# A decoder layer on eight cores: all five instruction orders rewritten by hand, and 23 zero products spread over other places

## The chip, the cores and the metric

The kernel runs as one program on the 8 cores of one Trainium2 chip. Every core does the same work on its own 4 of the 32 batch elements, and no core waits for another. The metric is the device time of the slowest core, in microseconds. Each run also gives the span of every core, from its first to its last instruction, and the clock that TensorE was granted (1.00 is 2.4 GHz, 0.5 is 1.2 GHz).

The engines are called PE (TensorE), ACT (ScalarE), DVE (VectorE), POOL (GpSimd) and SP (SyncE, which here only issues transfers).

## The reference

The input x is (32, 128, 128), and a context of the same shape comes with it. Three blocks follow each other, each on a layer norm of x and added to x:

```python
x = x + attention(layernorm(x))     # 8 heads of 64; inside: y = LN(o @ W_out + b) * gamma + beta, then (y + xn) / sqrt(2)
x = x + cross(layernorm(x), ctx)    # linear attention: phi(a) = (elu(a) + 1) ** 5, causal decay, divided by the sum of scores
x = x + ffn(layernorm(x))           # bit_linear 128 -> 512, depthwise conv of 3 taps, silu, bit_linear 512 -> 128
```

bit_linear quantizes its input per row to 8 bits (`round(x * 127 / absmax)`) and its weights to -1, 0, 1 times their mean magnitude.

## The kernel before

**Tiling.** Each core holds 4 batch elements of 128 rows (b = 0 to 3), with rows or channels on the 128 partitions. The projections for q and k work on pairs of batch elements (pr = 0, 1), in four banks per pair (i = which two of the four chunks, w = 0 for q and 1 for k). Attention works on 8 units k = 2b + s, each with 4 heads in one PSUM bank.

**Split products.** Products that need float32 accuracy are made from halves of float32r. ScalarE rounds an operand to its high part (`high_wqk`, `split_xt`, `split_wv`, `split_wf`, `split_xqt` on ScalarE). VectorE or GpSimd subtracts it to get the low part (`split_wqk`, `split_xt`, `split_wv`, `split_wf`, `split_xqt` there). TensorE multiplies high by high, low by high and high by low (`project_qk_hi`, `project_qk_lo`, `project_v`, `up_hi`, `up_lo`).

**The stages.** In front: layer norm (`stats1`, `aggr1`, `rstd1_of`, `norm1`), transposes, projections and their drains (`drain_qk`). Attention per unit: `scores`, `maxima` (a row maximum), `transpose_maxima`, `negmax`, `spread`, `subtract_maxima`, `exp`, `values`, `invert`, `divide`, `transpose_o`, `drain_ot`, `project_out`. Then the norm inside it (`stats_y`, `aggr_y`, `scale_y`), `residual1`, and the second norm (`stats2`, `aggr2`, `norm2`), each with an `rstd_of(i, b)` on GpSimd. The cross attention per b: `transpose_xh2`, `relu_c`, `square_c`, `fourth_c`, `exp_c`, `fifth_c`, `min_c`, `ctx_scores`, `decayed`, `ctx_values`, `den_inv`, `residual2`. The feed-forward part: `stats3`, `centre`, `absmax`, `step1`, `round1`, `quant1`, `transpose_xq`, `split_xqt`, `up_hi`, `up_lo`, `silu`, `absmax2`, `step2`, `round2`, `transpose_h`, `drain_ht`, `down`, `final`. Weight work with slack lies between: `scale_w2`, `round_w2`, `unround_w2` (the second weight matrix on VectorE), `fold` and `split_wf` (the first one times the convolution taps), `ctx_base`, `ctx_fifth`, `ctx_min`.

**What sets the order.** Each engine runs its own stream in the order in which the calls stand at the end of its block: there is no scheduler. Waits on semaphores stand inside the functions. An instruction behind a waiting one waits too.

**Zero products.** `keep_clock(n)` issues n products of a zero tile into the bank po. They compute nothing that is used. 34 stand in front of everything on TensorE, 6 behind the first transposes, 23 between `project_out(3, 1)` and `ctx_values(3)`, and 2 ahead of `down(3)`.

Of the kernel before, what the change touches and what calls it, by code (L numbers as in the profile page):

```python
# [51 lines left out]
def build_program():  # L52
# [36 lines left out]
    with stack:  # L89
# [282 lines left out]
        def _(act):  # L372
# [134 lines left out]
            exp(0)  # L507
            ctx_square()
            ctx_fourth()
            drain_qk(1, 0, 1)  # L510
            drain_qk(1, 1, 0)
            ctx_exp()
            exp(1)
            exp(2)
            split_wf(0)
            exp(3)
            split_wf(1)
            drain_ot(1)
            split_wf(2)
            drain_v(2)  # L520
            exp(4)
            split_convb()
            exp(5)
            drain_ot(3)
            drain_v(3)
            exp(6)
            relu_c(0)
            square_c(0)
            fourth_c(0)
            exp(7)  # L530
            exp_c(0)
            drain_ot(6)
            relu_c(1)
            square_c(1)
            fourth_c(1)
# [10 lines left out]
            square_c(3)  # L546
            round1(1)
            fourth_c(3)
            exp_c(3)
            split_xqt(1)  # L550
            centre(2)
            silu(0, 0)
            round1(2)
# [13 lines left out]
            drain_ht(3, 1)  # L567

        @block.vector
        def _(dve):  # L570
# [247 lines left out]
            norm1(0)  # L818
            split_wqk(0)
            split_wqk(1)  # L820
            split_xt(0)
            split_wqk(2)
            split_wqk(3)
            drain_qk(0, 0, 0)
            stats1(1)
            aggr1(1)
            drain_qk(0, 1, 1)
            norm1(1)
            maxima(0)
            maxima(1)  # L830
            split_xt(1)
# [5 lines left out]
            drain_qk(1, 0, 0)  # L837
# [21 lines left out]
            scale_y(0)  # L859
            scale_w2()  # L860
            invert(3)
            divide(3)
            drain_ot(2)
            maxima(6)
            residual1(0)
            maxima(7)
            invert(4)
            stats2(0)
            divide(4)
            aggr2(0)  # L870
            ctx_min()
# [60 lines left out]
            stats3(2)
            fifth_c(3)
            aggr3(2)
            min_c(3)
# [21 lines left out]
            step2_inv(1)
            unround_w2()
# [13 lines left out]
            drain_ht(3, 0)  # L972
# [4 lines left out]
        def _(pool):  # L977
# [173 lines left out]
        def _(pe):  # L1151
# [408 lines left out]
```

How the kernel before makes its waits and increments, by code:

```python
        @block.sync  # L339
        def _(sp):
            sp.dma_start(xin[:, 0:PAIR, :], x_d[:, 0:PAIR, :]).then_inc(x_in[0], 16)
            sp.dma_start(ident[:, :], ident_d).then_inc(ident_in, 16)
            sp.dma_start(cols[:, :, :], cols_d).then_inc(cols_in, 16)
            sp.wait_ge(wqk_in[0], 16)
            sp.dma_start(wv_raw[:, :], wv_d).then_inc(wv_in, 16)
            sp.dma_start(xin[:, PAIR:NB, :], x_d[:, PAIR:NB, :]).then_inc(x_in[1], 16)
            sp.wait_ge(wqk_in[1], 16)
# [8 lines left out]
            sp.dma_start(bout[:, :], bout_d.to_broadcast([3, D])).then_inc(bout_in, 16)  # L357
            sp.dma_start(low_rows[:, :], low_rows_d).then_inc(bout_in, 16)
            sp.dma_start(rows[:, :, :].rearrange("p r d -> p (r d)"),
                         rows_d.to_broadcast([P, 2 * D])).then_inc(rows_in, 16)
            sp.dma_start(conv[:, :, :].rearrange("p t h -> p (t h)"),
                         conv_d.to_broadcast([P, TAPS * HID])).then_inc(conv_in, 16)
            sp.dma_start(convb[:, :], convb_d).then_inc(convb_in, 16)
            sp.dma_start(decay[:, :], decay_d).then_inc(decay_in, 16)
            sp.dma_start(ctxv[:, :, 0:D], ctx_d.rearrange("b s d -> s b d")).then_inc(ctxv_in, 16)
            for b in range(NB):
                sp.wait_ge(xo_ok, b + 1)
                sp.dma_start(out_d[b], xo[:, b, :]).then_inc(stored, 16)
            sp.wait_ge(stored, 16 * NB)
```

## Time and profile before

| | |
|---|---|
| median of 3 runs | 67.49 us (67.24 to 67.59) |
| the profiled execution | 67.58 us |
| its slowest core | core 6, span 66.0 us |
| spans of the cores 0 to 7 | 64.7, 65.4, 65.8, 64.1, 64.2, 65.3, 66.0, 64.7 us |
| mean granted clock | 0.996 or more on seven cores, 0.973 on core 6 |
| busy on core 6 | PE 58.6 us, DVE 49.9, ACT 35.6, POOL 33.9 |

The time of an execution contains what lies before the first and behind the last instruction, so it is longer than the span: here 67.58 against 66.0. Times in rows are from the start of the core's own span. A busy PE is one that has a product under way; zero products count as busy.

### The profile page before, as it was taken

How to read it: one execution, taken by the hardware profiler on the slowest of the kernel's cores; microseconds unless marked ns; L12 is line 12 of the kernel's file. 1: busy time of each engine (PE TensorE's matmuls, PEld its weight loads, DVE VectorE, ACT ScalarE, POOL GpSimd, SP SyncE). 2: the span in 40 equal slices, each digit the busy share in tenths (PEclk: the TensorE clock that was granted, in tenths of full speed). 3: DMA queues.
4: the chain of work that ended last, by engine and by line, in shares of the span. 5: the costliest groups of instructions: out<-in, count | busy, mean ns of one | idle time of the engine just before them, and what ended most of it. 6: DMA issues, size and time to landing. Idle time of an engine off the chain costs nothing.

```text
span 66.0 us, 1454 instructions; the slowest of 8 cores (64.1 to 66.0 us)
## 1 busy us (share of the span) xinstructions
PE 58.6 (89%) x457; PEld 48.9 (74%) x457; DVE 49.9 (76%) x176; ACT 35.6 (54%) x86; POOL 33.9 (51%) x66
## 2 busy tenths in 40 slices
PE   0999988899999996996899599999999999999950
PEld 0678878687997785884795499778667778799820
DVE  2344697796769578699999793699998678888960
ACT  0731936089939679080304740087257985488720
POOL 4804595440745999999559530336673716411100
PEclk9999999999999999999999975799999999999999
DMA  0595459899984000000000000000000000000022
GB/s 0 174 227 150 133 86 148 256 239 119 150 319 144 4 5 0 0 0 10 0 0 0 0 0 0 0 0 10 5 0 0 0 0 0 5 0 10 0 79 79
DMA packets 3688, 3.88 MB, mean 59 GB/s; under 512 B 475, under 2 KB 2782, under 8 KB 3680
## 3 DMA queue, kind: packets, MB, share of 16 engines
q1 hardware_dynamic: 3392, 3.26, 21.3%
q10 hardware_dynamic: 288, 0.52, 3.8%
q8 instruction: 4, 0.07, 0.4%
q14 instruction: 4, 0.03, 0.2%
HBM read 3.52 MB, written 0.26 MB: 57 GB/s over the span
## 4 chain that ended last, share of the span: by engine, by line
PE 55%; DVE 24%; DMA 8%; issue 5%; ACT 3%; ACTq 1%; DVEq 0%
DMA wqk_raw<-wqk 8%; PE po L1273 7%; PE st_bank L1235 4%; PE ox L1311 4%; DVE rmax L647 4%; DVE wqk_lo L582 3%; PE work L1369 2%; PE work L1374 2%; PE work L1368 2%; DVE w_a L634 2%; DVE x L699 2%; PE pm L1311 2%; ACT hqt L490 2%; PE ox L1187 2%; PE st_bank L1368 2%
## 5 line engine op out<-in xcount | busy, mean ns | idle before, releaser
L993 POOL TENSOR_TENSOR rstd<-mv,half_pow 128x1 f32<-128x1 f32 x12 | 7.2, 600 | 11.0 <-DVE mv L706 5.5
L1156 PE MATMUL po<-zeros 128*128 128x256 bf16 x65 | 9.7, 301 | 1.8 <-DVE ones_f L572 1.8
L1273 PE MATMUL po<-v,probs 128*128 128x65 f32 x64 | 9.2, 291 | 0.0
L1156 PEld LDWEIGHTS po<-zeros 128*128 128x128 bf16 x65 | 6.9, 108 | 3.1 <-issue 1.7
L1273 PEld LDWEIGHTS po<-v,probs 128*128 128x128 f32 x64 | 8.6, 209 | 0.3
L647 DVE TRANSPOSE_TENSOR_REDUCE rmax<-st_bank 128x16 f32<-128x512 f32 x8 | 5.5, 702 | 1.6 <-PE st_bank L1235 1.6
L415 ACT ACTIVATE probs<-st_bank 128x512 f32<-128x512 f32 x8 | 4.7, 590 | 2.1 <-PE st_bank L1255 2.1
L422 ACT ACTIVATE ot<-ox,cols_sb 128x128 f32<-128x128 f32 x6 | 1.9, 364 | 6.1 <-PE ox L1289 6.1
L1235 PE MATMUL st_bank<-qt,kt 64*128 64x128 f32 x64 | 4.9, 287 | 0.2 <-DVE kt L609 0.2
L1235 PEld LDWEIGHTS st_bank<-qt,kt 64*128 64x128 f32 x64 | 4.0, 187 | 1.0 <-issue 0.7
L1311 PE MATMUL ox<-wout_sb,ot 128*128 128x128 f32 x24 | 4.4, 332 | 0.0
L411 ACT ACTIVATE v<-work 128x512 f32<-128x512 f32 x4 | 2.3, 594 | 3.6 <-PE work L1217 3.6
L1289 PE MATMUL ox<-ident,o_sb 128*128 128x128 f32 x16 | 3.2, 282 | 1.1 <-DVE ot L675 1.1
L1031 POOL TENSOR_TENSOR wf<-w_m,conv_sb 128x512 f32<-128x512 f32 x3 | 3.8, 1268 | 0.6 <-DMA conv_sb<-conv 0.6
L1311 PEld LDWEIGHTS ox<-wout_sb,ot 128*128 128x128 f32 x24 | 3.8, 238 | 0.0
L1035 POOL TENSOR_TENSOR wf_lo<-wf,wf_hi 128x512 fp32r<-128x512 f32 x3 | 3.8, 1263 | 0.0
L668 DVE TENSOR_TENSOR o_sb<-po,rden 128x256 f32<-128x256 f32 x8 | 3.3, 411 | 0.1
L1289 PEld LDWEIGHTS ox<-ident,o_sb 128*128 128x128 f32 x16 | 1.9, 148 | 1.8 <-DVE o_sb L668 1.5
L778 DVE TENSOR_REDUCE am<-hs 128x1 f32<-128x512 f32 (+1 forms) x5 | 2.9, 572 | 0.4 <-ACT hs L480 0.2
L1088 POOL TENSOR_TENSOR am_a<-am_c,wmean 128x1 f32<-128x1 f32 x4 | 0.9, 233 | 4.2 <-DVE am_c L783 2.6
L381 ACT ACTIVATE wqk_hi<-wqk_raw 128x256 fp32r<-128x256 f32 x4 | 1.4, 408 | 2.7 <-DMA wqk_raw<-wqk 2.7
L989 POOL TENSOR_TENSOR rstd<-mv,half_pow 128x2 f32<-128x2 f32 x2 | 1.4, 717 | 2.8 <-DVE mv L592 2.8
(234 smaller groups left out, 172.3 us busy)
## 6 DMA issues: line engine op xcount, KB each, us to landing
conv_sb<-conv SPq DMA_DIRECT2D x1, 768.0 KB, 9.8
wqk_raw<-wqk ACTq DMA_DIRECT2D x2, 256.0 KB, 4.3
xin<-x SPq DMA_DIRECT2D x2, 128.0 KB, 3.4
wv_raw<-wv SPq DMA_DIRECT2D x1, 256.0 KB, 3.2
w_raw<-w1t SPq DMA_DIRECT2D x1, 256.0 KB, 4.7
w_raw<-w2t SPq DMA_DIRECT2D x1, 256.0 KB, 4.7
ctxt_sb<-ctxt SPq DMA_DIRECT2D x1, 256.0 KB, 6.4
wout_sb<-wout SPq DMA_DIRECT2D x1, 256.0 KB, 6.5
```

The lines of the kernel that those rows point to most:

```text
L415: nc.scalar.activation(probs[k][:, :], unit_bank(k)[:, :], ACT.Exp, scale=DH ** -0.5)\
L647: nc.vector.tensor_reduce(rmax[:, b, BLK * s:BLK * s + KU], unit_bank(k)[:, :].rearrange("p (n i) -> p n i", i=BLK), AX.X, ALU.max, apply_ ...
L668: nc.vector.tensor_tensor(o_sb[:, b, HU * s:HU * s + HU, :], po[:, 0:HU * DE].rearrange("p (h e) -> p h e", e=DE)[:, :, 0:DH], rden[:, k, ...
L778: nc.vector.tensor_reduce(am2[:, b + part:b + part + 1], hs[:, b, cut], AX.X, ALU.max, apply_absolute_value=True)._wait_ge(hs_ok, b + part ...
L993: nc.gpsimd.tensor_tensor(rstd[:, i, b:b + 1], mv[:, i, b, 1:2], half_pow[:, 0:1], ALU.pow)\
L1031: nc.gpsimd.tensor_tensor(wf[:, t, :], w1_m[:, :], conv[:, t, :], ALU.mult)\
L1035: nc.gpsimd.tensor_tensor(wf_lo[:, t, :], wf[:, t, :], wf_hi[:, t, :].bitcast(F32), ALU.subtract)\
L1156: mm(po[:, 0:2 * P], zeros[:, 0:P], zeros[:, :], start=True, stop=True)
L1235: ins = mm(unit_bank(2 * b + s)[:, h * S:(h + 1) * S], kt[rows_s, h, tok], qt[rows_s, h, tok], start=(h == 0), stop=False, skip_group_chec ...
L1273: ins = mm(po[:, h * DE:(h + 1) * DE], probs[k][:, h * S:(h + 1) * S], v[:, b, HU * s + h, :], start=True, stop=True)
L1289: ins = nc.tensor.transpose(ox[:, c * S:(c + 1) * S], o_sb[:, b, 2 * c:2 * c + 2, :].rearrange("p h d -> p (h d)"), ident[:, :])
L1311: ins = mm(py, ot[:, b, c, :], wout[:, c, :], start=False, stop=(c == NCH - 1))
```

## The change

The calls that set the order of the five streams are rewritten on PE, DVE, ACT and POOL. SP's stream stays as it is. No function is changed. Three pieces of work go to another engine: `split_wqk(3)` from DVE to POOL, the drains `drain_qk(0, 0, 0)` and `drain_qk(1, 0, 0)` from DVE to ACT with `drain_qk(0, 0, 1)` going the other way, and `quant1(0)` from POOL to DVE. The two halves of the last `drain_ht` change places between ACT and DVE. Of the zero products, the 34 and the 6 in front stay. The other 25 become 23, in nine places from within `project_out(3)` to ahead of `up_hi(0, 0)`; there are none behind that.

The diff, cut to single lines of each stream (of the orders, the rows below tell more):

```diff
@@ scalar
             high_wqk(2)
+            split_xt(0)
             high_wqk(3)
-            split_xt(0)
+            drain_qk(0, 0, 0)
             split_wv()
-            warm_table()
-            drain_qk(0, 0, 1)
...
+            warm_table()
...
-            drain_ht(3, 1)
+            drain_ht(3, 0)
@@ tensor
             project_out(3, 0)
+            keep_clock(1)
             project_out(3, 1)
+            keep_clock(3)
+            eps_c(2)
             transpose_xh2(2)
-            keep_clock(6)
+            keep_clock(2)
             ctx_scores(1)
...
             transpose_xh2(3)
+            keep_clock(3)
             up_hi(0, 0)
+            ctx_scores(3)
             transpose_xq(1)
             up_lo(0, 0)
-            ctx_scores(3)
-            keep_clock(4)
             ctx_values(3)
...
             down(2)
-            keep_clock(2)
             down(3)
```

**In front, VectorE.** Between the normalized first pair (xh) and the drains of q and k. Before:

```order
L598 TENSOR_SCALAR xh<-xin,mv,rstd 128x128 x2
L582 TENSOR_TENSOR wqk_lo<-wqk_raw,wqk_hi 128x256 x2
L602 TENSOR_TENSOR xt_lo<-work0,xt_hi 128x256
L582 TENSOR_TENSOR wqk_lo<-wqk_raw,wqk_hi 128x256 x2
L609 TENSOR_TENSOR qt<-st_bank2,cols_sb 128x2x256
L588 BN_STATS st<-xin 128x6 x2
L592 BN_AGGR mv<-st 128x2 x2
L609 TENSOR_TENSOR kt<-work1,cols_sb 128x2x256
L598 TENSOR_SCALAR xh<-xin,mv,rstd 128x128 x2
```

And now:

```order
L583 TENSOR_TENSOR wqk_lo<-wqk_raw,wqk_hi 128x256 x3
L603 TENSOR_TENSOR xt_lo<-work0,xt_hi 128x256
L589 BN_STATS st<-xin 128x6 x2
L593 BN_AGGR mv<-st 128x2 x2
L610 TENSOR_TENSOR kt<-po,cols_sb 128x2x256
L599 TENSOR_SCALAR xh<-xin,mv,rstd 128x128 x2
L610 TENSOR_TENSOR kt<-work1,cols_sb 128x2x256
```

Three of the four subtractions are left and stand ahead of xt_lo. The first drain is that of k from po, and the second pair is normalized (xh) ahead of the last drain.

**In the middle, VectorE.** From the scaled output norm of batch element 0 (yt) to the maxima of its last two units. Before:

```order
L691 SCALAR_TENSOR_TENSOR yt<-ox,mv,gamma_c 128x128
L634 TENSOR_SCALAR w2_a<-w2_raw,wscale 128x512
L663 RECIPROCAL rden<-po 128x4
L668 TENSOR_TENSOR o_sb<-po,rden 128x256
L675 TENSOR_TENSOR ot<-ox,cols_sb 128x256
L647 TENSOR_REDUCE rmax<-st_bank0 128x16
L699 SCALAR_TENSOR_TENSOR x1<-yt,rstd,xr 128x128
L647 TENSOR_REDUCE rmax<-st_bank1 128x16
```

And now:

```order
L692 SCALAR_TENSOR_TENSOR yt<-ox,mv,gamma_c 128x128
L664 RECIPROCAL rden<-po 128x4
L676 TENSOR_TENSOR ot<-ox,cols_sb 128x256
L669 TENSOR_TENSOR o_sb<-po,rden 128x256
L635 TENSOR_SCALAR w2_a<-w2_raw,wscale 128x512
L700 SCALAR_TENSOR_TENSOR x1<-yt,rstd,xr 128x128
L648 TENSOR_REDUCE rmax<-st_bank0 128x16
L704 BN_STATS st<-x1 128x6
L664 RECIPROCAL rden<-po 128x4
L707 BN_AGGR mv<-st 128x2
L669 TENSOR_TENSOR o_sb<-po,rden 128x256
L648 TENSOR_REDUCE rmax<-st_bank1 128x16
```

The scaling of w2 (w2_a, `scale_w2`) stands behind the drain of ot and the division (o_sb), and `residual1(0)` (x1) ahead of both maxima, with `divide(4)` ahead of the second.

**In the middle, GpSimd.** From the folded weights (wf) to the last piece of the bias (convb_hl). Before:

```order
L1031 TENSOR_TENSOR wf<-w1_m,conv_sb 128x512 x2
L1092 TENSOR_TENSOR ck_2<-ck_2,ck_t 128x512
L1035 TENSOR_TENSOR wf_lo<-wf,wf_hi 128x512 x2
L1024 TENSOR_TENSOR xr<-xr,beta_c 128x256
L993 TENSOR_TENSOR rstd<-mv,half_pow 128x1
L1060 TENSOR_SCALAR convb_hi<-convb_hi,low_rows 2x512
L1035 TENSOR_TENSOR wf_lo<-wf,wf_hi 128x512
L993 TENSOR_TENSOR rstd<-mv,half_pow 128x1 x2
L1064 TENSOR_TENSOR convb_hl<-convb_sb,convb_hi 2x512
```

And now:

```order
L1035 TENSOR_TENSOR wf_lo<-wf,wf_hi 128x512
L1024 TENSOR_TENSOR xr<-xr,beta_c 128x256 x2
L1092 TENSOR_TENSOR ck_2<-ck_2,ck_t 128x512
L993 TENSOR_TENSOR rstd<-mv,half_pow 128x1
L1035 TENSOR_TENSOR wf_lo<-wf,wf_hi 128x512 x2
L993 TENSOR_TENSOR rstd<-mv,half_pow 128x1 x2
L1060 TENSOR_SCALAR convb_hi<-convb_hi,low_rows 2x512
L1064 TENSOR_TENSOR convb_hl<-convb_sb,convb_hi 2x512
```

Two of the three wf_lo stand behind the first rstd of the output norm, one behind the other, and both add_beta (xr) ahead of it. Further down on VectorE, `round_w2` moves from ahead of the second `step2_inv` to between `norm2(3)` and `split_xqt(0)`.

## Rows read from the trace of the kernel before

**Rows 1.** The page of core 6: an engine's busy time, share, instructions.
```profile
PE 58.6 (89%) x457; PEld 48.9 (74%) x457; DVE 49.9 (76%) x176; ACT 35.6 (54%) x86; POOL 33.9 (51%) x66
```

**Rows 2.** The list of cores: span and mean granted clock.
```profile
core 2: 65.8 us, clock 0.999
...
core 6: 66.0 us, clock 0.973
```

**Rows 3.** Timeline of PE on core 2 in front: start, duration, work, [idle before].
```profile
1.74 6.69 PE L1156 MATMUL po<-zeros 128*128 128x256 bf16 x34 [1.74 <-DVE ones_f L572]
...
9.12 0.39 PE L1187 MATMUL st_bank<-xt_hi,wqk_hi 128*128 128x256 f32 x1
...
11.44 0.35 PE L1187 MATMUL ox<-xt_hi,wqk_hi 128*128 128x256 f32 x1 [0.41 <-DVE wqk_lo L582]
...
13.72 0.72 PE L1235 MATMUL st_bank<-qt,kt 64*128 64x128 f32 x8 [0.23 <-DVE kt L609]
...
14.56 0.48 PE L1215 MATMUL work<-wv_hi,xt_hi 128*128 128x512 f32 x1
```

**Rows 4.** Windows of core 6: PE, PEld, DVE, ACT, POOL busy, PEclk, DMA.
```profile
38.60:45.00 6.40, 6.20 (x39) 5.71 (x39) 4.66 (x22) 1.77 (x7) 1.65 (x3) 0.73 0.01 3
```

**Rows 5.** Timeline of PE on core 6, the zero products in front.
```profile
1.75 5.20 PE L1156 MATMUL po<-zeros 128*128 128x256 bf16 x34 [1.75 <-DVE ones_f L572]
```

**Rows 6.** Instructions by tile, wqk_lo on core 6: shortest, median, longest in ns.
```profile
L582 DVE TENSOR_TENSOR wqk_lo<-wqk_raw,wqk_hi x4: 415/416/1539, 6.4 to 8.4; 128x256 fp32r<-128x256 f32 x4
```

**Rows 7.** Timeline of POOL on core 2.
```profile
14.67 0.74 POOL L1017 TENSOR_TENSOR xr<-xr,xin 128x256 f32<-128x256 f32 x1
...
27.52 2.48 POOL L1035 TENSOR_TENSOR wf_lo<-wf,wf_hi 128x512 fp32r<-128x512 f32 x2
...
32.04 1.26 POOL L1035 TENSOR_TENSOR wf_lo<-wf,wf_hi 128x512 fp32r<-128x512 f32 x1
...
36.41 1.26 POOL L1064 TENSOR_TENSOR convb_hl<-convb_sb,convb_hi 2x512 fp32r<-2x512 f32 x1
```

**Rows 8.** Timeline of DVE on core 2.
```profile
29.58 1.39 DVE L634 TENSOR_SCALAR w_a<-w_raw,wscale 128x512 f32<-128x512 f32 x1
...
32.40 1.06 DVE L699 SCALAR_TENSOR_TENSOR x<-yt,rstd,xr 128x128 f32<-128x128 f32 x1
...
36.40 1.35 DVE L710 TENSOR_SCALAR xh<-x,mv,rstd 128x128 f32<-128x128 f32 x1
...
38.34 0.33 DVE L699 SCALAR_TENSOR_TENSOR x<-yt,rstd,xr 128x128 f32<-128x128 f32 x1
...
48.61 0.28 DVE L772 TENSOR_TENSOR xqt_lo<-work,xqt_hi 128x128 fp32r<-128x128 f32 x1
...
56.03 0.51 DVE L638 TENSOR_SCALAR w_a<-w_a 128x512 f32<-128x512 f32 x1
```

**Rows 9.** Timeline of PE on core 2, the middle and the end.
```profile
32.00 0.41 PE L1289 MATMUL ox<-ident,o_sb 128*128 128x128 f32 x2 [0.60 <-DVE ot L675]
...
34.79 1.08 PE L1273 MATMUL po<-v,probs 128*128 128x65 f32 x8
...
37.80 0.33 PE L1330 MATMUL work<-ident,xh 128*128 128x128 f32 x1 [0.53 <-DVE xh L710]
...
38.56 0.41 PE L1289 MATMUL ox<-ident,o_sb 128*128 128x128 f32 x2 [0.42 <-DVE ot L675]
...
49.03 0.47 PE L1366 MATMUL work<-convb_hl,ones_r 128*128 128x512 f32 x1
...
52.59 0.47 PE L1366 MATMUL work<-convb_hl,ones_r 128*128 128x512 f32 x1
...
63.09 0.38 PE L1393 MATMUL st_bank<-w_t,hqt 128*128 128x128 bf16 x4
```

**Rows 10.** The page's groups on core 6: busy, mean ns, idle before.
```profile
L647 DVE TRANSPOSE_TENSOR_REDUCE rmax<-st_bank 128x16 f32<-128x512 f32 x8 | 5.5, 702 | 1.6 <-PE st_bank L1235 1.6
```

More of the change, by code:

```diff
@@ L507, in _ @@
             exp(0)
+            exp(1)
+            drain_qk(1, 0, 1)
+            drain_qk(1, 0, 0)
             ctx_square()
             ctx_fourth()
-            drain_qk(1, 0, 1)
+            drain_v(2)
+            exp(2)
             drain_qk(1, 1, 0)
-            ctx_exp()
[L513 to L521, printed above, removed]
+            exp(3)
+            split_wf(0)
+            drain_ot(1)
+            split_wf(1)
+            split_wf(2)
+            exp(4)
+            ctx_exp()
             split_convb()
+            drain_ot(3)
             exp(5)
-            drain_ot(3)
             drain_v(3)
@@ L546, in _ @@
             square_c(3)
+            exp_c(3)
+            fourth_c(3)
             round1(1)
-            fourth_c(3)
-            exp_c(3)
+            centre(2)
             split_xqt(1)
-            centre(2)
+            round1(2)
             silu(0, 0)
-            round1(2)
             centre(3)
@@ L859, in _ @@
             scale_y(0)
+            invert(3)
+            drain_ot(2)
+            divide(3)
             scale_w2()
-            invert(3)
-            divide(3)
-            drain_ot(2)
+            residual1(0)
             maxima(6)
-            residual1(0)
+            stats2(0)
+            invert(4)
+            aggr2(0)
+            divide(4)
             maxima(7)
[L867 to L871, printed above, removed]
             stats_y(1)
-            negmax(3)
             aggr_y(1)
             scale_y(1)
+            invert(5)
+            negmax(3)
+            norm2(0)
             spread(3)
-            invert(5)
-            norm2(0)
             divide(5)
@@ L881, in _ @@
             residual1(1)
+            ctx_min()
             drain_ot(5)
             stats2(1)
+            invert(6)
             aggr2(1)
-            invert(6)
+            divide(6)
             fifth_c(0)
-            divide(6)
+            stats_y(2)
             min_c(0)
-            stats_y(2)
             aggr_y(2)
-            norm2(1)
             scale_y(2)
             invert(7)
+            norm2(1)
             decayed(0)
@@ L912, in _ @@
             decayed(1)
+            residual1(3)
             step1(0)
-            residual1(3)
             fifth_c(2)
@@ L920, in _ @@
             residual2(1)
+            quant1(0)
             stats3(1)
@@ L924, in _ @@
             norm2(3)
+            round_w2()
+            den_inv(2)
             split_xqt(0)
             absmax(1)
-            den_inv(2)
+            residual2(2)
             absmax_r(1)
+            stats3(2)
             step1(1)
-            residual2(2)
+            aggr3(2)
+            fifth_c(3)
+            min_c(3)
             quant1(1)
[L932 to L935, printed above, removed]
             absmax(2)
+            absmax_r(2)
+            step1(2)
             decayed(3)
             split_xqt(1)
-            absmax_r(2)
+            quant1(2)
             den_inv(3)
-            step1(2)
             residual2(3)
@@ L1104, in _ @@
             bout_low(1)
-            scale_rows()
             bout_rest(1)
             fold(0)
+            scale_rows()
+            fold(1)
             bout_pieces()
-            fold(1)
             fold(2)
+            split_wf(0)
+            add_beta(0)
+            add_beta(1)
             ctx_fifth()
-            split_wf(0)
+            rstd_of(1, 0)
             split_wf(1)
-            add_beta(0)
-            rstd_of(1, 0)
-            mask_convb()
             split_wf(2)
@@ L1119, in _ @@
             rstd_of(1, 1)
+            mask_convb()
             split_convb()
-            add_beta(1)
             rstd_of(2, 1)
```

69 lines of the change are left out of this document (33 added, 36 removed).

## The prediction, made before the changed kernel ran

> **What bounds the kernel now.** I read the list of cores first, then the page, then the timelines of TensorE, VectorE and GpSimd side by side, mostly on core 2, whose clock never fell in the middle. TensorE is busy for 89% of the span [rows 1], so the order of its work and its waits set the end. Two cores end last, for different reasons [rows 2]. Core 2 starts late: its 34 zero products last 6.69 us against 5.20 on core 6, and its first projection starts at 9.12 [rows 3, 5]. Core 6 starts early, but between 38.6 and 45.0 its granted clock averages 0.73 where core 2 kept 1.00, that is, for part of that stretch it had 1.2 and not 2.4 GHz [rows 4]. Without that fall it would have ended about 1.5 us sooner, since core 2 goes from its output projection at that place to the context scores in 1.96 us and core 6 took 3.48 (my reading of both timelines). So I follow core 2: 65.8 us of span, and the profiled execution took 67.58, that is 1.55 more than the slowest core's 66.03. The median of the runs is 67.49, 0.09 below the profiled execution, so the two can be used for one another.
>
> TensorE's waits on core 2 are few and nearly all end on VectorE. They are 0.41 for wqk_lo and 0.23 for the kt drain in front [rows 3], then 0.60, 0.53 and 0.42 between 31 and 39 us [rows 9]. Behind these stand VectorE instructions that last much longer than their like. One of four wqk_lo subtractions takes 1.54 us, the others 0.42, beside GpSimd's wv_lo [rows 6]. The scaling of w2 takes 1.39, residual1(0) 1.06 and norm2(0) 1.35, where residual1(1) takes 0.33 [rows 8]. Each overlaps a large GpSimd instruction and ends 0.1 to 0.3 after one ends: residual1(0) at 33.46 after wf_lo at 33.30, norm2(0) at 37.75 after convb_hl at 37.67 [rows 7]. The w2 scaling is the worse kind: it is asked for during the pair of wf_lo that ends at 30.00 [rows 7], and ends only at 30.97, so the GpSimd instruction behind them (add_beta, 0.71) went ahead of it too.
>
> So a VectorE instruction with its operands in SBUF stands still beside a large GpSimd one, by these rows, and the price is one GpSimd instruction (norm2) or two (w2). I keep both as bounds. The Trainium skill ("SBUF — State Buffer", who interferes with whom) says the same as an exclusive lock on a shared port pair, where the second to issue fully blocks until the first is done; by that rule one GpSimd instruction would be the whole price, and of w2's 1.39 us only 0.85 would be explained.
>
> **The change, part by part.**
>
> *Front.* VectorE loses the fourth wqk_lo and the first qt drain, GpSimd and ScalarE get them. On GpSimd the subtraction is 128x256 like add_x, 0.74 [rows 7]. It needs wqk_hi(3), which ScalarE now makes behind xt_hi, at about 9.4 on core 2, so wqk_lo(3) is there at about 10.2. A bank takes TensorE 0.71 us on this timeline (six products at 0.12), so it wants wqk_lo(3) two banks and a third later, at 9.12 + 1.42 + 0.24 = 10.8. The wait goes, and the four banks end at 9.12 + 2.84 = 11.95 instead of about 12.7. TensorE then needs the transposes of the second pair, whose chain is GpSimd's wqk_lo(3), scale_xh, rstd (to about 11.3) and VectorE's norm1 (0.6): 12.0, just in time. The transposes (0.25) fill the wait for the kt drain. Scores take 0.6 + 0.6, so project_v(0) starts at about 13.5 instead of 14.56 [rows 3]: **-1.1**. wv_lo moves behind rstd, to about 12.8, and is still early. The exponential's warm-up is moved behind the first exponentials, a 0.2 us ScalarE instruction beside other work: 0. If the landing of x's second pair or of w1 and w2 is late, up to 0.4 of this is given back.
>
> *From there to 30 us* the same products follow each other in another order, and TensorE hardly waits. GpSimd's chain starts with w1_m, 1.1 us sooner, unless the convolution weights are not there (on core 6 they land at about 21). I count 0 here.
>
> *drain_ot(2) ahead of scale_w2.* transpose_o(3) waited 0.60 at 32.00 [rows 9] because the drain stood behind the 1.39 us scaling [rows 8]. Now the drain comes first. The wait goes: **-0.6**, and transpose_o(3) stands at 30.3.
>
> *residual1(0) ahead of maxima(6), and GpSimd's wf_lo(1) and (2) behind rstd(1,0).* Counting GpSimd from w1_m at 21.05: three folds, one wf_lo and ctx_fifth at 1.26 to 1.28 each, gamma, beta and bout 1.1, both add_beta 1.4, gives 29.9, so rstd(1,0) is there at about 30.5. residual1(0) waits for just that, and wf_lo(1) starts at that same moment. It stands still for 1.26 and ends at about 31.95. Behind it on VectorE are maxima(6) (0.70 [rows 10]), stats2, invert(4), aggr2 (0.4 together) and divide(4) (about 0.4), to 33.45, and values(5) on TensorE waits for divide(4). TensorE is done with values(4) and project_out(1) at 32.5, so it idles for 1.0 us, and values(5) starts at 33.5 instead of 34.79 [rows 9]: **+0.4** against the -1.7 so far. This is the term I trust least. At best residual1(0) slips in ahead of wf_lo(1) and the wait is nearly nothing (-1.0 more); at worst it stands behind both wf_lo, 1.25 more, and values(5) starts where it did.
>
> *norm2(0) ahead of spread(3).* It meets mask_convb (0.68) rather than convb_hl. I take half of a wait: submax(3) is not the place of a gain, but transpose_xh2(0), at 37.80 now [rows 9], comes at about 36.3. residual1(1) then stands in convb_hl and pushes ctx_min and drain_ot(5), so project_out(2) waits 0.5; norm2(1) ahead of decayed(0) costs 0.2. At project_out(3) the gain is about 1.2: **+0.1**.
>
> *quant1(0) from GpSimd to VectorE, round_w2 into the stretch before split_xqt(0).* There VectorE is full and up_hi(0) starts 0.14 after split_xqt(0) ends [rows 8, 9]. quant1 adds 0.2, round_w2 0.5 [rows 8]: **+0.7**. The three zero products now ahead of up_hi(0) lie in that wait. up_hi(0) stands at 48.5 instead of 49.03.
>
> *ctx_scores(3) ahead of transpose_xq(1), four zero products less.* From up_hi(0) to up_hi(1) it is 3.56 us now [rows 9]. Without the zeros (0.44) it is 3.1, if xq(1) and xqt_lo(1) are ready at 3.1 too; by VectorE's row of instructions they are so at 3.1. **-0.5**. From there TensorE runs without a wait, as now. silu(0) comes 0.6 later behind round1(2), which nothing waits for until 5 us later.
>
> *The tail.* ScalarE takes the first half of the last drain, VectorE the second. down(3) starts at 63.09, 0.15 behind ScalarE's drain [rows 9]; the two zero products stand in that wait. **-0.1**.
>
> Sum: -1.1 - 0.6 + 0.4 + 0.1 + 0.7 - 0.5 - 0.1 = -1.1, so 64.7 of span on a core like core 2. Core 6, without a fall of the clock, is held by its late convolution weights to about the same. With 1.55 added: 66.25. I go to **66.4**, since on cores with late landings part of the front's gain is given back.
>
> **The rivals.**
>
> *A. The clock falls again.* Core 6 idled 0.54 and 0.42 before its fall. My sum puts 1.0 us of idle into one place and another 0.5 some 5 us later; the 23 zero products all stand behind project_out(3), too late for both. If it falls on a core like core 2, the price is core 6's 1.5: 64.7 + 1.5 + 1.55 = 67.75, which is about no change; on an earlier core, 67.0. For it: the single gap is longer than either of core 6's. Against: the waits of 0.60 and 0.42 go, and on seven of eight cores nothing fell.
>
> *B. Both wf_lo go ahead of residual1(0)* (the other side). Then values(5) starts at about 34.75 after 2.25 us of idle, 1.25 of the sum is gone (65.95 of span, 67.5), and after such an idle time the clock falls: +1.5, **69.0**. It decides when rstd(1,0) ends after VectorE asks, and GpSimd has no wait between its two wf_lo. For it: w2's 1.39. Against: the 1.54 subtraction and norm2(0) got in between two GpSimd instructions.
>
> *C. VectorE gets in first.* If VectorE asks for residual1(0) in the gap before wf_lo(1), GpSimd waits 0.3 instead. The +0.4 becomes -0.6: 63.7 + 1.55 = 65.3. For it: add_x in front took 0.91 and not 0.74, behind the subtraction. Against: the semaphore must reach VectorE before GpSimd starts its next instruction. The Trainium skill ("SBUF — State Buffer", who interferes with whom) gives the pair to whichever starts first, which would make this a race; the trace of before shows no case that VectorE won by a hair.
>
> *D. The front's gain is eaten by landings.* All cores then wait for w1, w2, the context or the convolution weights: 67.3, no change.
>
> **How the numbers follow.** The forecast has 0.47 (66.0 to 66.9), A 0.2, B 0.13, C 0.1, D 0.1. What can be told from no change is about 0.5%, that is 67.15 to 67.83. Faster is the forecast, C and a third of A with part of D: 0.66. Same is the rest of A and D: 0.18. Slower is B and a little of A: 0.16. The range from 65.3 to 68.0 leaves out B's full price.
>
> **What would show it.** Right: no wait for wqk_lo, kt or the drain of o at 32; project_v(0) 4.4 after the first projection instead of 5.4; a residual1(0) of over 1.2 us and a TensorE wait of about 1 us at values(5); w2's scaling at 0.45; up_hi(1) 3.1 behind up_hi(0). Wrong: a granted clock under 0.9 on any core from 31 to 45 us, a residual1(0) of 2.5 us, or waits for landings before 20 us on the slowest core.

## The result, and the profile after

The changed kernel takes 71.0 us (median of four; three of them 70.41 to 71.34) against 67.48 for the kernel before in the same minutes. The ratio is 1.050 [1.040, 1.059]: slower, where 66.4 and "faster" were predicted. The rival that came true is B, both wf_lo ahead of residual1(0), and it cost more than B's 69.0. Of the five orders four are new; SP's is as it was.

The list of cores comes first again [rows 2]. Core 5 alone kept its clock in the middle; core 7 ends last. The profiled run took 71.34 us, 1.6 more than core 7's span.

```profile
core 2: 66.1 us, clock 0.974
...
core 5: 66.9 us, clock 0.993
...
core 7: 69.7 us, clock 0.925
```

The middle, on core 5: DVE first, then POOL, then PE (start, duration, engine, line, work, [idle before <- what ended it]). L635 is the scaling of w2, L700 is residual1, L1035 is wf_lo, L1273 are the products of values.

```profile
31.55 0.48 DVE L635 TENSOR_SCALAR w_a<-w_raw,wscale 128x512 f32<-128x512 f32 x1
32.10 2.57 DVE L700 SCALAR_TENSOR_TENSOR x<-yt,rstd,xr 128x128 f32<-128x128 f32 x1
34.59 0.70 DVE L648 TRANSPOSE_TENSOR_REDUCE rmax<-st_bank 128x16 f32<-128x512 f32 x1
```

```profile
31.52 0.55 POOL L993 TENSOR_TENSOR rstd<-mv,half_pow 128x1 f32<-128x1 f32 x1
32.04 2.48 POOL L1035 TENSOR_TENSOR wf_lo<-wf,wf_hi 128x512 fp32r<-128x512 f32 x2
```

```profile
36.16 1.08 PE L1273 MATMUL po<-v,probs 128*128 128x65 f32 x8 [1.89 <-DVE o_sb L669]
...
41.00 0.22 PE L1308 MATMUL ox<-bout_b,ones_b 128*128 128x128 bf16 x1 [0.61 <-DVE ot L676]
```

Three things stand out. The scaling of w2 takes 0.48 us where it took 1.39 [rows 8]. residual1(0) asks at 32.10, just as the rstd it needs is there and the first wf_lo starts, and ends at 34.67, 0.15 behind the second wf_lo. It took 1.06 before [rows 8]. And values(5) on TensorE waits 1.89 us for the division into o_sb, which is queued behind residual1(0) (before: no wait of its own there [rows 9]). All 8 cores show this: residual1(0) takes 2.57 or 2.58, TensorE waits 1.89 to 1.92.

What follows that wait is in the windows (PE, PEld, DVE, ACT and POOL busy with the number of instructions, then granted clock, DMA share, GB/s). Core 7, which ends last, and core 5, in the same stretch [rows 4]:

```profile
35.40:45.60 10.20, 10.09 (x50) 8.90 (x50) 7.05 (x22) 2.52 (x7) 3.64 (x6) 0.50 0.00 0
```

```profile
35.40:45.60 10.20, 8.56 (x68) 6.99 (x69) 9.65 (x38) 4.19 (x14) 4.75 (x7) 1.00 0.01 2
```

Core 7 has 1.2 GHz for all of it, and TensorE does 50 instructions instead of 68. The fall is on 7 of 8 cores, begins at 35.3 to 37.1 us (from 0.2 ahead of the end of the 1.9 us wait to 1.5 behind it), and lasts 3.4 us on cores 2, 3 and 4, 6.8 on 0, 1 and 6, and 10.2 on core 7. From values(5) to up_hi(0) core 5 takes 14.58 us and core 7 18.02.

In front, on core 5 (PE, then DVE, then POOL; L599 is norm1, L1001 is wv_lo, L1167 are the transposes of x):

```profile
13.05 0.33 PE L1167 MATMUL po<-ident,xh 128*128 128x128 f32 x1 [0.78 <-DVE xh L599]
13.73 0.33 PE L1167 MATMUL po<-ident,xh 128*128 128x128 f32 x1 [0.35 <-DVE xh L599]
...
15.09 0.50 PE L1215 MATMUL work<-wv_hi,xt_hi 128*128 128x512 f32 x1
```

```profile
11.59 2.08 DVE L599 TENSOR_SCALAR xh<-xin,mv,rstd 128x128 f32<-128x128 f32 x2
```

```profile
11.65 1.26 POOL L1001 TENSOR_TENSOR wv_lo<-wv_raw,wv_hi 128x512 fp32r<-128x512 f32 x1 [0.16 <-ACT wv_hi L389]
12.87 0.72 POOL L1017 TENSOR_TENSOR xr<-xr,xin 128x256 f32<-128x256 f32 x1
```

The waits for wqk_lo and kt [rows 3] are gone, but the two norm1 instructions take 2.08 us and not 0.6: the first stands beside wv_lo, the second beside add_x. TensorE waits 0.78 and 0.35 for the transposes, and project_v(0) comes 5.95 us after the first projection (9.14 on this core), where it came after 5.44 [rows 3].

The context stretch and the tail, PE on core 5 (up_hi(0), up_hi(1), down(3)):

```profile
50.74 0.47 PE L1366 MATMUL work<-convb_hl,ones_r 128*128 128x512 f32 x1
53.72 0.47 PE L1366 MATMUL work<-convb_hl,ones_r 128*128 128x512 f32 x1
...
64.22 0.38 PE L1393 MATMUL st_bank<-w_t,hqt 128*128 128x128 bf16 x4 [0.38 <-DVE hqt L808]
```

up_hi(1) is 2.98 behind up_hi(0), 3.56 before [rows 9]. down(3) now waits for VectorE's half of the drain.

### The profile page after: what moved, and what is told of

Same layout as the page of the kernel before. It is cut to its first block, busy times and chain, and to the rows that moved or that the text cites. A ratio compares the mean times of both kernels' runs of the same rounds, so it can differ in the third digit from the quotient of the medians.

```text
span 69.7 us, 1451 instructions; the slowest of 8 cores (66.1 to 69.7 us)
## 1 busy us (share of the span) xinstructions
PE 61.1 (88%) x455; PEld 50.9 (73%) x455; DVE 50.3 (72%) x175; ACT 36.3 (52%) x88; POOL 32.8 (47%) x66
## 4 chain that ended last, share of the span: by engine, by line
PE 40%; DMA 17%; POOL 13%; DVE 9%; issue 8%; SPq 7%; ACT 2%; POOLq 0%
DMA conv_sb<-conv 10%; PE po L1273 7%; DMA wqk_raw<-wqk 6%; POOL wf L1031 5%; DVE x L700 4%; PE ox L1311 3%; PE po L1156 3%; PE work L1369 2%; PE work L1374 2%; PE work L1368 2%; POOL xr L1024 2%; POOL ck L1092 2%; POOL wf_lo L1035 2%; PE ox L1289 2%; PE pm L1311 2%
## 5 line engine op out<-in xcount | busy, mean ns | idle before, releaser
L993 POOL TENSOR_TENSOR rstd<-mv,half_pow 128x1 f32<-128x1 f32 x12 | 6.7, 560 | 13.6 <-DVE mv L707 7.8
L1273 PE MATMUL po<-v,probs 128*128 128x65 f32 x64 | 10.8, 325 | 1.9 <-DVE o_sb L669 1.9
L1273 PEld LDWEIGHTS po<-v,probs 128*128 128x128 f32 x64 | 10.1, 240 | 2.6 <-issue 2.1
L1035 POOL TENSOR_TENSOR wf_lo<-wf,wf_hi 128x512 fp32r<-128x512 f32 x3 | 3.7, 1259 | 0.0
L1289 PE MATMUL ox<-ident,o_sb 128*128 128x128 f32 x16 | 3.7, 320 | 0.0
L700 DVE SCALAR_TENSOR_TENSOR x<-yt,rstd,xr 128x128 f32<-128x128 f32 x4 | 3.6, 900 | 0.1
L589 DVE BATCH_NORM_STATS2 st<-xin 128x6 f32<-128x128 f32 x4 | 1.0, 285 | 3.5 <-DMA xin<-x 3.5
L599 DVE TENSOR_SCALAR xh<-xin,mv,rstd 128x128 f32<-128x128 f32 x4 | 2.5, 664 | 1.2 <-POOL rstd L989 1.2
L664 DVE RECIPROCAL rden<-po 128x4 f32<-128x4 f32 x8 | 1.4, 174 | 2.7 <-PE po L1273 2.7
```

The lines of the kernel that those rows point to most:

```text
L700: nc.vector.scalar_tensor_tensor(x1[:, b, :], yt[:, b, :], rstd[:, 1, b:b + 1], xr[:, b, :], ALU.mult, ALU.add)._wait_ge(rstd_ok[1], b + 1 ...
L993: nc.gpsimd.tensor_tensor(rstd[:, i, b:b + 1], mv[:, i, b, 1:2], half_pow[:, 0:1], ALU.pow)\
L1035: nc.gpsimd.tensor_tensor(wf_lo[:, t, :], wf[:, t, :], wf_hi[:, t, :].bitcast(F32), ALU.subtract)\
L1273: ins = mm(po[:, h * DE:(h + 1) * DE], probs[k][:, h * S:(h + 1) * S], v[:, b, HU * s + h, :], start=True, stop=True)
L1289: ins = nc.tensor.transpose(ox[:, c * S:(c + 1) * S], o_sb[:, b, 2 * c:2 * c + 2, :].rearrange("p h d -> p (h d)"), ident[:, :])
```

## The experiments

The theory: two VectorE instructions, norm1(1) and residual1(0), stand still beside GpSimd's; the second makes TensorE wait 1.9 us, and that wait lets the clock fall. The rival: the new orders cost by themselves (VectorE too full, too few zero products early), and the stalls would move elsewhere if removed.

The first four ran beside each other; the kernel before had 67.53 (67.42 to 68.05) there.

**hold_wf**, the changed kernel with

```
             rstd_of(1, 0)
+            pool.wait_ge(x1_ok, 1)
             split_wf(1)
             split_wf(2)
```

> The changed kernel with one wait more: GpSimd holds the second and third wf_lo until residual1(0) has written x1. Theory (residual1(0) stands still behind both wf_lo, TensorE idles for that and its clock falls behind the idle time): residual1(0) takes 0.35 us and not 2.57, TensorE's wait ahead of values(5) shrinks from 1.9 us to under 0.2, the granted clock stays at 1.00 until 60 us on seven or eight cores, and the time is 66.5 to 67.3, at or just below the kernel before. Rival 1 (the clock falls for another reason, say the zero products that now stand behind project_out(3) only): residual1(0) is short, but the clock still falls on several cores and the time stays above 69. Rival 2 (GpSimd's work is itself what the end waits for, so holding it back costs what it gives): no fall, but 68 or more.

Measured: 65.83 us, ratio 0.972 [0.965, 0.978], faster than the kernel before, and 0.7 us below the range that was expected. One wait on GpSimd gives back 5.2 us, so with that stall gone the new orders gain, and the rival is out. On core 0 residual1(0) and values(5) read, with no wait at values(5):

```profile
32.07 0.35 DVE L700 SCALAR_TENSOR_TENSOR x<-yt,rstd,xr 128x128 f32<-128x128 f32 x1
```

```profile
32.56 2.50 POOL L1035 TENSOR_TENSOR wf_lo<-wf,wf_hi 128x512 fp32r<-128x512 f32 x2 [0.53 <-DVE x L700]
```

```profile
34.05 1.00 PE L1274 MATMUL po<-v,probs 128*128 128x65 f32 x8
```

No core's clock fell in the middle. GpSimd's 0.53 us of waiting costs nothing: TensorE waits for nothing longer than 0.15 us from there to 61 us.

**zeros_gap**, the changed kernel with the wait kept but filled:

```
             project_out(1, 1)
+            pe.wait_ge(v_ok, 3)
+            for _ in range(17):
+                mm(work[0][:, 0:2 * P], zeros[:, 0:P], zeros[:, :], start=True, stop=True)
             values(5)
```

> The changed kernel with 17 zero products (0.11 us each, 1.8 us, into a bank that is free there) between project_out(1, 1) and values(5), in the place of the idle time. Nothing about residual1(0) changes. Theory (it is the idle time that makes the clock fall): residual1(0) still takes 2.57 us, values(5) starts where it did, the granted clock stays at 1.00, and the slowest core ends near where core 5 did, the only one without a fall (66.9 of span): 68.0 to 68.6. Rival (the clock falls for another reason): still a fall on most cores, 70.5 to 71.5. The difference of this run from the changed kernel is the price of the clock, the difference from the run that holds wf_lo is the price of the wait.

Measured: 68.38 us, 1.011 [1.006, 1.016]. The list of cores has a clock of 1.000 on all 8. PE on core 4:

```profile
33.56 2.02 PE L1447 MATMUL work<-zeros 128*128 128x256 bf16 x17
35.66 1.08 PE L1273 MATMUL po<-v,probs 128*128 128x65 f32 x8
```

So the 71.0 splits: 71.0 - 68.4 = 2.6 us are the clock's, 68.4 - 65.8 = 2.6 us the wait's (the kernel before was at 67.48 beside the first and 67.53 beside the other two). It was the idle time that brought the clock down here; with TensorE at work on zeros for the same 2 us it did not fall on any core in any of four runs.

**hold_wv** and **hold_both**. hold_wv is the changed kernel with GpSimd's wv_lo held until norm1(1) is through; hold_both has both holds:

```
             rstd1_of(1)
+            pool.wait_ge(xh_ok, 4)
             split_wv()
```

> The changed kernel with one wait more in front: GpSimd holds wv_lo until norm1(1) has written the second pair of xh. Theory (in front norm1(1) stands still beside wv_lo, 1.35 us in place of 0.34, and TensorE waits 0.78 and 0.35 for the transposes): norm1(1) takes 0.6 for both, TensorE's wait there goes to 0.1, project_v(0) then waits 0.3 to 0.5 for wv_lo, and 0.6 to 0.8 us are won in front. The middle is as in the changed kernel, so the clock still falls: 70 to 70.8, or less if the fall moves. Rival (GpSimd's wv_lo is needed so soon that the wait only moves): project_v(0) starts no sooner, time as the changed kernel.

> Both waits together. Theory: the two prices add up, 65.9 to 66.7, faster than the kernel before by 1 to 2%. Rival (late landings of the weights or GpSimd's chain hold the middle): no better than the run that holds wf_lo alone.

Measured: hold_wv 70.51 us (70.31 to 70.57 in three of four runs), hold_both 69.69 (69.52 to 69.86 in six). hold_wv lies in the range that was expected (70 to 70.8), but by luck: the front's gain was lost again to a granted clock that no theory had. hold_both is 3 us worse than expected for the same reason. Its list of cores:

```profile
core 0: 62.5 us, clock 0.999
core 1: 61.3 us, clock 1.000
core 2: 67.5 us, clock 0.852
...
core 7: 67.7 us, clock 0.851
```

In front, on core 1 (DVE, PE), the stall is gone and project_v(0) comes 4.59 us after the first projection at 7.61:

```profile
10.06 0.60 DVE L599 TENSOR_SCALAR xh<-xin,mv,rstd 128x128 f32<-128x128 f32 x2
```

```profile
12.20 0.50 PE L1217 MATMUL work<-wv_hi,xt_hi 128*128 128x512 f32 x1
```

Windows of core 2, granted clock third from the end:

```profile
8.00:13.00 5.00, 5.00 (x49) 4.58 (x47) 3.46 (x10) 3.40 (x9) 3.10 (x5) 1.00 0.73 161
15.00:40.00 25.00, 24.86 (x211) 21.57 (x210) 18.05 (x55) 14.20 (x32) 16.51 (x23) 0.81 0.15 48
```

So the front's gain is real where the clock stays (core 1 ends at 61.3), and six cores run at 0.81 of the clock from 13.5 to 14.3 us to their end. Neither the trace of before nor that of the changed kernel has this level.

The next four ran together (the kernel before: 67.71).

**one_wf**, the hold between the two wf_lo, so that one stands beside residual1(0), as the prediction had assumed:

```
             rstd_of(1, 0)
             split_wf(1)
+            pool.wait_ge(x1_ok, 1)
             split_wf(2)
```

> The changed kernel with GpSimd's second wf_lo (split_wf(2)) alone held until residual1(0) is through, so that one wf_lo stands beside it, which is what the prediction assumed. If the lock is held through instructions that follow without a wait, residual1(0) takes 1.3 us here (2.57 with two), TensorE waits 0.6 to 0.7 at values(5), and the time lies halfway between 65.8 (both held) and 68.4 (both beside it, clock kept): 67.1. If that shorter wait still lets the clock fall on some cores: 68.5 to 69.5. If residual1(0) stands still whatever the number of wf_lo, it is 2.5 us and 71.

Measured: 67.23 us, 0.995 [0.992, 0.998]. DVE, then PE, on core 1:

```profile
31.95 1.35 DVE L700 SCALAR_TENSOR_TENSOR x<-yt,rstd,xr 128x128 f32<-128x128 f32 x1
```

```profile
34.78 1.08 PE L1274 MATMUL po<-v,probs 128*128 128x65 f32 x8 [0.68 <-DVE o_sb L669]
...
39.62 0.22 PE L1309 MATMUL ox<-bout_b,ones_b 128*128 128x128 bf16 x1 [0.61 <-DVE ot L676]
```

Each wf_lo beside residual1(0) is one step: 65.8, 67.2, 68.4 us for none, one, two with the clock kept. Behind a wait of 0.68 the clock fell on no core of the profiled run.

**wf_round_late**, hold_wf with `round_w2()` back behind `step2(0)`.

> hold_wf with the rounding of w2 (0.5 us of VectorE) back at its old place behind step2(0). The prediction put +0.7 on quant1(0) and this rounding in front of up_hi(0), 0.5 of it the rounding: if so 65.3. If VectorE has slack there with the wf_lo wait gone, or the rounding only moves ahead of the hidden layer's own reductions and is paid there, 65.8, no change. If w2 then comes late for the first down product: 66 to 66.5.

Measured: 65.72 us, 0.972 [0.968, 0.975], the same as hold_wf. up_hi(0) comes 38.83 us after the first projection on core 1, in hold_wf 38.85 on core 0. The rounding's place costs nothing.

**before_drain**, the kernel before with one piece of the change:

```
+            invert(3)
+            drain_ot(2)
+            divide(3)
             scale_w2()
-            invert(3)
-            divide(3)
-            drain_ot(2)
```

> The kernel before with one piece of the change alone: drain_ot(2) and divide(3) ahead of the 1.39 us scaling of w2. The prediction priced this at -0.6, the wait of transpose_o(3): 66.9 if that is right. If the 0.6 is given back because the scaling now stands ahead of maxima(6) and residual1(0), whose results values(5) and transpose_xh2(0) wait for: 67.5, no change. If a denser TensorE up to there brings a lower granted clock: 69 or more.

Measured: 71.40 us (71.27 to 72.61 in four runs), 1.056 [1.051, 1.061]. DVE, POOL and PE on core 2:

```profile
30.67 2.40 DVE L634 TENSOR_SCALAR w_a<-w_raw,wscale 128x512 f32<-128x512 f32 x1
```

```profile
30.32 0.55 POOL L993 TENSOR_TENSOR rstd<-mv,half_pow 128x1 f32<-128x1 f32 x1
30.87 0.68 POOL L1060 TENSOR_SCALAR convb_hi<-convb_hi,low_rows 2x512 fp32r<-2x512 f32 x1
31.52 1.26 POOL L1035 TENSOR_TENSOR wf_lo<-wf,wf_hi 128x512 fp32r<-128x512 f32 x1
```

```profile
34.61 0.30 PE L1245 MATMUL pm<-ident,rmax 128*64 128x128 f32 x1 [1.66 <-DVE rmax L647]
```

The drain's wait went, and the scaling, now asked for 1.4 us later (counted from the first projection), met the rest of an rstd, the mask and a wf_lo in a row and stood through all three. On core 6 it took 0.48, that core's TensorE waited 0.82 and its span was 64.1. There, too, it was asked for 0.3 us behind the start of the rstd (0.32 to 0.35 on the others), but VectorE got in, and the rstd took 0.81 instead of 0.55:

```profile
29.33 0.48 DVE L634 TENSOR_SCALAR w_a<-w_raw,wscale 128x512 f32<-128x512 f32 x1
29.03 0.81 POOL L993 TENSOR_TENSOR rstd<-mv,half_pow 128x1 f32<-128x1 f32 x1
```

The clock fell on five of the seven others, but not in one place. On cores 0 and 4 it fell at the end of the 1.7 us wait, for 10.2 us. On cores 1, 5 and 7 it fell some 6 us later, 1.2 to 1.6 us behind the end of a wait of 0.42 that follows one of 0.52, for 3.4 us.

**both_no6**, hold_both without the `keep_clock(6)` behind the first transposes.

> hold_both without the 6 zero products behind the first pair of transposes, so that TensorE idles there until wqk_hi is ready. If the granted clock of 0.81 from 14 us on comes of TensorE being dense in front, idle time there removes it: all cores end at 61.3 to 62.8, as the full-clock cores of hold_both do, and the time is 64.3. If it comes of what follows (the block of projections, scores and project_v without a wait), cores fall as before and the time is 69.5. If the idle time instead leaves the clock at 1.2 GHz for the first projections, the front is longer by 1 to 3 us: 66 to 67.

Measured: 69.73 us, 0.81 on two to six cores in each of six runs. It is not those zero products.

The third four (the kernel before: 67.45).

**drain_held**, before_drain with `pool.wait_ge(w2_a_ok, 1)` between `rstd_of(1, 0)` and `mask_convb()`.

> before_drain with one wait more: GpSimd goes on to mask_convb and wf_lo only when w2 is scaled. In before_drain the scaling stood still for 2.4 us on seven cores and TensorE waited 1.7 us for maxima(6) (71.4 us). If that collision is its whole loss, the scaling takes 0.5 to 0.7, residual1(0) stands behind one wf_lo for 1.1 to 1.4, TensorE waits under 0.9 at that place, no clock falls, and the prediction's -0.6 for the drain shows: 66.9. If the drain's 0.6 is given back at the next wait in any case: 67.5. If the scaling still stands still: 71.

Measured: 68.08 us (67.94 to 68.62) in the three runs without a 0.81, 1.013 [1.006, 1.019]; the two others took 71.84 and 71.96. The 66.9 that was expected did not come. DVE and PE on core 2:

```profile
29.46 0.48 DVE L634 TENSOR_SCALAR w_a<-w_raw,wscale 128x512 f32<-128x512 f32 x1
...
30.51 1.73 DVE L699 SCALAR_TENSOR_TENSOR x<-yt,rstd,xr 128x128 f32<-128x128 f32 x1
```

```profile
32.93 0.30 PE L1246 MATMUL pm<-ident,rmax 128*64 128x128 f32 x1 [1.19 <-DVE rmax L647]
```

The stall moved on to residual1(0), behind the mask and one wf_lo. The wait at this place was 0.2 in the kernel before; the drain's 0.6 is given back and more. Four cores had 3.4 us at 1.2 GHz. Only core 5 fell right behind the wait of 1.18. Cores 2, 4 and 7 fell at 38.5 to 39.3, each 1.2 to 1.4 us behind the end of the 0.42 that follows the 0.53; core 6 of the kernel before fell at the same place behind the same two waits. Core 2:

```profile
38.60:41.90 3.30, 3.30 (x18) 3.30 (x17) 1.93 (x9) 0.00 (x0) 1.10 (x2) 0.50 0.00 0
```

**both_gap_qt**, **both_gap_kt**, **both_wv_late**: hold_both with a pause for TensorE placed into its dense front. The first two have, ahead of `transpose_x(1)`, `pe.wait_ge(qk_ok[0][1][0], 1)` and `pe.wait_ge(qk_ok[0][1][1], 1)`; the third has wv_lo behind scale_xh(1) and add_x(0).

> hold_both with TensorE waiting for ScalarE's drain of the second qt ahead of the second pair of transposes, which puts about 0.35 us of idle time at 11.5 us into a stretch that has none from the first projection to 14 us. If a short pause there is enough to keep the cores at full clock: spans of 61.7 to 63.2 and a time of 64.5, the fastest so far. If the granted clock still falls to 0.81 at 13.5 to 14.5 us on four or more cores: 69.8.

> The same with the wait for VectorE's drain of the second kt instead, 0.8 to 0.9 us of idle time at 11.5 us, near the 1.14 us of hold_wf, which kept its clock on all cores. If the pause is what keeps the clock: no 0.81, and 65.2 to 65.6. If the pause doesn't matter and the two norm1 instructions beside wv_lo kept the clock in some other way: 0.81 again, 70.

> hold_both with GpSimd's wv_lo two instructions later (behind scale_xh(1) and add_x(0), 1.2 us), so that TensorE comes to the third product of project_v(0) 0.3 to 0.6 us before wv_lo is there, at 13.7 us. If a pause there still keeps the clock: 64.6 to 65. If it comes too late, since some cores fell at 13.4 us: 0.81 on some cores and 69.8.

Measured: 69.9, 70.65 and 70.46 us. The pauses came (from 0.46, 1.01 and 0.97 us on in the PE rows of the profiled runs), and still two or four cores fell to 0.81 in 4 of 5, 6 of 6 and 4 of 5 runs. The runs in which none fell gave 65.05 (both_gap_qt) and 65.56 (both_wv_late).

The last four (the kernel before: 67.49) were to tell the kernel from the chip and the size of the pause from its place. **both_kt_first** has `drain_qk(0, 1, 1)` ahead of `norm1(1)` on VectorE, **both_scores** has `scores(0)` ahead of `transpose_x(1)`; the other two repeat hold_wf and hold_both.

> hold_both with VectorE's drain of the second kt ahead of norm1(1), so that the second pair of transposes comes some 1.2 us late, as late as in hold_wf, but with no VectorE instruction standing still beside wv_lo. If a pause of that size and place keeps TensorE's clock, no core falls to 0.81 and the time is that of hold_wf (65.6 to 66). If 1.0 us of pause did not help in both_gap_kt because the pause is not what counts: 0.81 on two to six cores and 70.5.

> hold_both with scores(0) ahead of the second pair of transposes, the order of the kernel before, which puts its kt wait (0.2 to 0.5) between the halves of scores(0). Full-clock cores reach project_v(0) 4.8 to 5.0 after their first projection. If that order keeps the clock: 64.5 to 65. If not: 0.81 on two or more cores, 70.

> hold_wf once more, on the same chip and in the same minutes as the kernels with wv_lo held, with more rounds for its interval. If the 0.81 belongs to the kernels with wv_lo held: no core falls, 65.8. If it belonged to the chip or the hour: 0.81 in about as many of its runs as in theirs, and a median of 69 or more.

> hold_both once more as the other control: 0.81 on two to seven cores in every run, 69.7, if it belongs to the kernel.

Measured: both_kt_first 65.68 and 66.56 us in two runs, 70.4 to 70.9 in four; both_scores 65.31 and 65.69, then 70.12 and 70.78; hold_wf_again 65.75 and 65.86, then 70.8 to 71.3 in four; hold_both_again 64.92 and 65.02, then 69.32 and 69.77. Every long one has two or four cores at 0.81. The ratios without the long ones are 0.981 [0.973, 0.989] for both_kt_first, 0.972 [0.966, 0.977] for both_scores and 0.976 [0.971, 0.981] for hold_wf_again. The expectations for both controls were wrong: on this chip hold_wf falls as often as hold_both, and hold_both keeps its clock in two of four runs. The table counts runs with 0.81 on at least two cores.

| chip | kernel before | wv_lo not held | wv_lo held |
|---|---|---|---|
| first | 0 of 7 | hold_wf 0 of 4, zeros_gap 0 of 4 | hold_wv 4 of 4, hold_both 6 of 6 |
| second | 1 of 12 | one_wf 1 of 9, wf_round_late 0 of 4, before_drain 0 of 4 | both_no6 6 of 6 |
| third | 0 of 7 | drain_held 2 of 5 | both_gap_qt 4 of 5, both_gap_kt 6 of 6, both_wv_late 4 of 5 |
| fourth | 0 of 11 | hold_wf_again 4 of 6 | both_kt_first 4 of 6, both_scores 2 of 4, hold_both_again 2 of 4 |

## Why the prediction was wrong

The table puts the stages side by side, on one core each that kept its clock: us after that core's first projection, from the PE rows.

| kernel, core | project_v(0) | values(5) | up_hi(0) | up_hi(1) | last down |
|---|---|---|---|---|---|
| before, 2 | 5.44 | 25.67 | 39.91 | 43.47 | 53.97 |
| changed, 5 | 5.95 | 27.02 | 41.60 | 44.58 | 55.08 |
| one_wf, 1 | 5.91 | 25.76 | 40.35 | 43.33 | 53.86 |
| hold_wf, 0 | 5.90 | 24.93 | 38.85 | 41.82 | 52.34 |
| hold_both, 1 | 4.59 | 23.58 | 37.50 | 40.47 | 51.00 |

- **The step that failed first: "It stands still for 1.26 and ends at about 31.95."** The prediction chose one wf_lo as the price of residual1(0) and gave two a chance of 0.13. Two is what all 8 cores showed, 2.57 us. one_wf shows what the choice was worth: with one, the kernel is at 67.2, with two and the clock kept at 68.4. The evidence stood in its own rows: w2's 1.39 us [rows 8] was more than one GpSimd instruction. The prediction took both as bounds and then took the lower, because norm2(0) had got in. The Trainium skill ("SBUF — State Buffer", who interferes with whom) has the engine that issues second blocked until the other's instruction is through. By that rule one wf_lo, 1.26 us, would be the whole price, and the trace bears it out in one_wf (1.35); with the second wf_lo following at once, 2.57 us here decides against it, as 2.40 in before_drain does.
- **The clock (rival A's and B's price).** The single wait of 1.9 us brought the clock down on 7 of 8 cores, for 3.4 to 10.2 us, where core 6 of the kernel before had 3.4 us of it at a cost of 1.5: 2.6 us on the median time, 3.4 on core 7. The length of the wait does not decide alone. In the profiled runs the clock fell at the end of, or within 1.5 us behind, a wait of 1.9 on 7 of 8 cores (with it filled, zeros_gap, on none), of 1.7 on 2 of 7 (before_drain), of 1.2 on 1 of 8 (drain_held), of 0.68 on none (one_wf). Behind the later pair of 0.53 and 0.42 it fell on 1 of 8 cores in the kernel before, on 3 of the 6 still at full clock in before_drain and on 3 of 7 in drain_held. Whether the longer wait some 4 us ahead of that pair made those falls more frequent was not tried.
- **The front, -1.1.** The waits for wqk_lo and kt went, as said. The term failed at "VectorE's norm1 (0.6)": wv_lo had been moved right beside it, the same collision as residual1(0), and the prediction had checked only that wv_lo "is still early" for TensorE. Measured +0.5 instead of -1.1. With wv_lo held it is 5.44 to 4.59, -0.85, somewhat less than the 1.1.
- **drain_ot(2), -0.6.** The wait went. But alone it is worth less than nothing (before_drain +3.8 us, drain_held +0.8 in the runs without a 0.81, each by its ratio to the kernel before beside it), since the scaling moves into GpSimd's next block. In the changed kernel, whose GpSimd order is another, the scaling takes 0.48, as predicted.
- **quant1(0) and the rounding, +0.7.** Wrong. The rounding's part, put at 0.5, is 0.0 (wf_round_late). quant1(0)'s part was not tried by itself. From project_v(0) to up_hi(0) hold_wf takes 32.95 us against 34.47: the waits of before in that stretch (0.60, 0.53 and 0.42 [rows 9], and three of 0.19 to 0.21) go, 2.1 us, and four more zero products and what else changed place take back 0.6.
- **ctx_scores(3) and four zeros less, -0.5.** Right: 3.56 to 2.98.
- **The tail, -0.1.** Wrong sign and small: from the first down product to the last group of them 1.88 us before and 1.91 after, with a wait of 0.38 for VectorE's half.
- **residual1(1) in convb_hl, project_out(2) waits 0.5.** Right on core 5, whose clock stayed: 0.61. In hold_wf it isn't there, as the later work no longer meets convb_hl.

Rival B named the mechanism, its condition (rstd ends after VectorE asks, no wait between the two wf_lo) and 2.25 us of idle time (1.9 came). It missed 2.0 us of the time: the front lost 0.5 instead of gaining 1.1, and the fall lasted longer than B's 1.5 us of cost; the rounding's 0.5, which B had counted in, did not come. Two of the signs named for being wrong were there: a clock under 0.9 between 31 and 45 us, and a residual1(0) of over 2.5 us.

Not settled: why VectorE gets in between wv_lo and add_x on all 8 cores (TensorE starts on the first norm1's result at 13.05 on core 5, and add_x ends only at 13.59) and not between two wf_lo; why it got in on core 6 of before_drain alone; and what sets off 0.81. The held wv_lo makes it far more frequent on the first two chips (16 of 16 runs against 1 of 25), which was shown; on the third it is 14 of 16 against drain_held's 2 of 5; on the fourth hold_wf falls as often as hold_both. So how much of it is the kernel's and how much the chip's stays open. Pauses of 0.23 to 1.2 us did not stop it.

## What to carry to other kernels

Before moving work on VectorE or GpSimd, lay both timelines over each other and ask of each SBUF-to-SBUF VectorE instruction which GpSimd instructions run without a wait from the moment it asks. Count all of them as the worst price: VectorE got in between two of them in some places here and stood through up to three in others. If one of the two engines has slack, make that one wait: one semaphore wait on GpSimd turned 71.0 us into 65.8. Run the result more than once and on more than one chip: on the fourth, 4 of 6 runs of the same kernel had the clock of 0.81, and its median of 70.9 was above the 67.5 of the kernel before. And count a long wait of TensorE as its length and, beside it, the risk of a fall of the clock; if it can't be removed, zero products in it saved 2.6 us here.

## What the runs showed of the hardware that was not expected

- A granted clock of 0.81, from 4.2 to 6.0 us after a core's first projection to its end, mostly on pairs of cores (0 and 1, 2 and 3, 4 and 5, 6 and 7), whose falls are about 0.2 us apart, each in its core's own time (in hold_both 14.1 and 14.3 on cores 2 and 3, with 0 and 1 at full clock). It takes 5 to 6 us of a span: 67.5 against 61.3 to 62.5 in the same run. The kernel before has it in 1 of 37 runs beside the experiments, so what a denser front gains (hold_both's 64.9 to 65.0 us against hold_wf's 65.3 to 65.9) may be lost on the next execution. The Trainium skill ("TensorE: Matmul & The Clock Gate", part 1) names a peak-current limiter that takes a whole die to 13/16 of the clock. The level agrees (13/16 is 0.81); that the whole die falls does not, as only cores 2 and 3 of the first die fell in hold_both's profile.
- A VectorE instruction can stand through three GpSimd instructions in a row (2.40 us for one of 0.48, before_drain), and whether it does differs between cores of one execution: core 6, which asked at the same point of the rstd, shows 0.48.
